# The head loop of sparse and local attention with the masks, the key norm and the rotation rebuilt, and the scores ahead of the turned probabilities on TensorE

### What does this kernel compute?

```python
S, NH, D, RATIO, TOPK, WIN = 1024, 16, 128, 4, 8, 128
q = apply_rope(rmsnorm(hidden @ Wq + bq, qn_w), pos)              # per head
ck = apply_rope(rmsnorm(entries @ Wk + bk, kn_w), block_ends)     # 256 compressed keys, one for all heads
cv = entries @ Wv + bv
sc = einsum('bhsd,bcd->bhsc', q, ck) * scale
sc = where(block_ends <= pos, sc, -1e30)
tv, ti = top_k(sc, TOPK)
sel = tv > -5e29
e = exp(tv - max(tv)) * sel
pw = e / maximum(sum(e), 1e-9)
ctx_sparse = einsum('bhsk,bhskd->bhsd', pw, cv[ti])
lk = apply_rope(rmsnorm(hidden @ Wlk + blk, kn_w), pos)           # per head
lv = hidden @ Wlv + blv
sl = q . (previous and own tile of lk) * scale, with -1e30 outside the window
ctx_local = softmax(sl) @ (previous and own tile of lv)
out = concat_heads((ctx_sparse + ctx_local) * 0.5) @ Wo + bo
```

### What does the change do?

The mask matmul over all score columns goes; a matmul of 32 columns masks the compressed keys at the diagonal, and the near keys are masked by VectorE, which adds an f32 mask and takes the maximum in one instruction and writes the masked scores to SBUF. Score columns of compressed keys end at the tile's last visible key instead of at a multiple of 128. The query's normalization moves out of the rotation into the scale of the exponentials; the key's is a multiply on GpSimd. The rotation is two operations on queries and keys together, in the pair's own step instead of the next. The clamp of the sums is left to the first tile, and the factor 0.5 goes into a copy on ScalarE. On TensorE the scores of n-3 come directly after the turned queries and keys, ahead of the turned probabilities and the values. The diff, cut to its core:

```diff
--- before.py
+++ after.py
...
@@ -462,10 +464,14 @@
 
         def end_col(t):
 
-            return SPARSE + P * (((t + 1) * P // RATIO + P - 1) // P)
+            return SPARSE + (t + 1) * P // RATIO
 
         def blocks(t):
-            return range(first_col(t) // P, end_col(t) // P)
+            return range(first_col(t) // P, (end_col(t) + P - 1) // P)
+
+        def keys(t, b):
+
+            return min(P, end_col(t) - b * P)
 
         SPLIT = 4
         FINISH = 7
...
@@ -532,6 +538,22 @@
                         for j in range(2):
                             mm = nc.tensor.transpose(ps[:, FLIP, j * P:(j + 1) * P], turn[:, m % 2, j, :], ident[:])
                         mm.then_inc(flipped, 1)
+                    m = n - 3
+                    if live(m, first, last):
+
+                        t = m % T
+                        lo, hi = first_col(t), end_col(t)
+                        bank = SCORE + m % 2
+                        pe.wait_ge(flip_ready, i - 2)
+                        if m >= 2 or not first:
+                            pe.wait_ge(exp_ready, i - 4)
+                        q = qkT[:, m % KV_RING, 0, :]
+                        for b in range(lo // P, 2):
+                            nc.tensor.matmul(ps[:, bank, b * P:(b + 1) * P], q, qkT[:, (m - 1 + b) % KV_RING, 1, :],
+                                             start=True, stop=True)
+                        nc.tensor.matmul(ps[:, bank, SPARSE:hi], q, ckT[:, 0:hi - SPARSE], start=True, stop=False)
+                        nc.tensor.matmul(ps[:, bank, hi - P // RATIO:hi], identb[:], ends[:], start=False,
+                                         stop=True).then_inc(scores_done, 1)
...
@@ -550,26 +572,11 @@
                         if m >= 1 or not first:
                             pe.wait_ge(ctx_ready, i - 6)
                         for b in blocks(t):
-                            value = (qkv[:, (m - 1 + b) % V_RING, 2 * DA:3 * DA] if b < 2 else ckv[:, b - 2, DA:2 * DA])
-                            mm = nc.tensor.matmul(ps[:, CTX, 0:P], value, probsT[:, m % 2, b * P:(b + 1) * P],
+                            rows = keys(t, b)
+                            value = (qkv[:, (m - 1 + b) % V_RING, 2 * DA:3 * DA] if b < 2 else ckv[0:rows, b - 2, DA:2 * DA])
+                            mm = nc.tensor.matmul(ps[:, CTX, 0:P], value, probsT[0:rows, m % 2, b * P:(b + 1) * P],
                                                   start=(b == blocks(t)[0]), stop=(b == blocks(t)[-1]))
                         mm.then_inc(ctx_done, 1)
-                    m = n - 3
-                    if live(m, first, last):
-
-                        t = m % T
-                        lo, hi = first_col(t), end_col(t)
-                        bank = SCORE + m % 2
-                        pe.wait_ge(flip_ready, i - 2)
-                        if m >= 2 or not first:
-                            pe.wait_ge(exp_ready, i - 4)
-                        nc.tensor.matmul(ps[:, bank, lo:hi], identb[:], mask[:, t, lo:hi], start=True, stop=False)
-                        q = qkT[:, m % KV_RING, 0, :]
-                        for b in range(lo // P, 2):
-                            nc.tensor.matmul(ps[:, bank, b * P:(b + 1) * P], q, qkT[:, (m - 1 + b) % KV_RING, 1, :],
-                                             start=False, stop=False)
-                        nc.tensor.matmul(ps[:, bank, SPARSE:hi], q, ckT[:, 0:hi - SPARSE], start=False,
-                                         stop=True).then_inc(scores_done, 1)
...
         @block.vector
         def _(dve):
+            nc.vector.memset(probs[:], 0.0).then_inc(cleared, 1)
+            dve.wait_ge(cleared, 1)
             dve.wait_ge(tables_ready, 1)
+            dve.wait_ge(mask_in, 32)
...
@@ -607,20 +617,18 @@
                         dve.wait_ge(proj_done, i + 1)
                         nc.vector.tensor_tensor(qkv[:, n % V_RING, :], ps[:, PROJ + n % 2, 0:3 * DA], bias[:, n // T, :],
                                                 ALU.add).then_inc(qkv_ready, 1)
-                    m = n - 1
+                    m = n
                     if live(m, first, last):
 
-                        dve.wait_ge(rstd_ready, i)
-                        for j in range(2):
-                            r = rs[:, m % 2, j:j + 1]
-                            row = qkv[:, m % V_RING, j * DA:(j + 1) * DA]
-                            nc.vector.scalar_tensor_tensor(turn[:, m % 2, j, :], row, r, straight[:, j, m % T, :],
-                                                           ALU.mult, ALU.mult)
-                            ins = nc.vector.scalar_tensor_tensor(
-                                cross[:, m % 2, j, :].rearrange("p (b c) -> p b c", b=2),
-                                row[:, 0:ROT_A].rearrange("p (b c) -> p b c", b=2)[:, ::-1, :], r,
-                                crossed[:, j, m % T, :].rearrange("p (b c) -> p b c", b=2), ALU.mult, ALU.mult)
-                        ins.then_inc(rope_ready, 1)
+                        if m >= 2 or not first:
+                            dve.wait_ge(flipped, i - 1)
+                        dve.wait_ge(qkv_ready, i + 1)
+                        row = qkv[:, m % V_RING, 0:2 * DA].rearrange("p (j c) -> p j c", j=2)
+                        nc.vector.tensor_tensor(turn[:, m % 2], row, straight[:, :, m % T, :], ALU.mult)
+                        nc.vector.tensor_tensor(
+                            cross[:, m % 2].rearrange("p j (b c) -> p j b c", b=2),
+                            row[:, :, 0:ROT_A].rearrange("p j (b c) -> p j b c", b=2)[:, :, ::-1, :],
+                            crossed[:, :, m % T, :].rearrange("p j (b c) -> p j b c", b=2), ALU.mult).then_inc(rope_ready, 1)
                     m = n - 4
                     if live(m, first, last):
 
@@ -631,8 +639,11 @@
                                                        PICKED / 2, expo[:, m % 2, 0:wide], ALU.is_ge, ALU.mult,
                                                        accum_out=sums[:, m % 2, 1:2]).then_inc(picked, 1)
                         dve.wait_ge(picked, i - 3)
-                        nc.vector.tensor_scalar(sums[:, m % 2, :], sums[:, m % 2, :], 1e-9, 2.0, ALU.max, ALU.mult).then_inc(sums_ready, 1)
-                        dve.wait_ge(sums_ready, i - 3)
+                        if t == 0:
+                            nc.vector.tensor_scalar(sums[:, m % 2, :], sums[:, m % 2, :], 1e-9, 1.0, ALU.max, ALU.mult).then_inc(sums_ready, 1)
+                            dve.wait_ge(sums_ready, pair * 2 + m // T + 1)
+                        if live(n - 3, first, last):
+                            dve.wait_ge(scores_done, i - 2)
                         nc.vector.reciprocal(recip[:, m % 2, :], sums[:, m % 2, :]).then_inc(recip_ready, 1)
                     if splits(n, pair, first, last):
                         split_high(*splits(n, pair, first, last))
@@ -641,14 +652,19 @@
 
                         t = m % T
                         lo, hi, bank = first_col(t), end_col(t), SCORE + m % 2
-                        dve.wait_ge(scores_done, i - 2)
-                        nc.vector.tensor_reduce(negmax[:, m % 2, 0:1], ps[:, bank, lo:SPARSE], AX.X, ALU.max, negate=True)
-                        nc.vector.max(tops[:, m % 2, :], ps[:, bank, SPARSE:hi]).then_inc(tops_ready, 1)
+                        if not live(n - 4, first, last):
+                            dve.wait_ge(scores_done, i - 2)
+                        nc.vector.tensor_tensor_reduce(masked[:, m % 2, lo:SPARSE], ps[:, bank, lo:SPARSE], near[:, lo:SPARSE], 1.0,
+                                                       MASKED, ALU.add, ALU.max, tops[:, m % 2, 0:1])
+                        nc.vector.max(tops[:, m % 2, 1:9], ps[:, bank, SPARSE:hi]).then_inc(tops_ready, 1)
                         dve.wait_ge(tops_ready, i - 2)
-
-                        nc.vector.tensor_scalar(negmax[:, m % 2, 1:2], tops[:, m % 2, 0:1], -1.0, -MASKED * 1e-10,
-                                                ALU.mult, ALU.min)
-                        nc.vector.match_replace(marked[:, m % 2, 0:hi - SPARSE], tops[:, m % 2, :], ps[:, bank, SPARSE:hi],
+                        dve.wait_ge(rstd_ready, i - 2)
+                        nc.vector.tensor_scalar(negmax[:, m % 2, :], tops[:, m % 2, 0:2], rs[:, t, 0:1], -1.0,
+                                                ALU.mult, ALU.mult).then_inc(negated, 1)
+                        if t == 0:
+                            dve.wait_ge(negated, i - 2)
+                            nc.vector.tensor_scalar(negmax[:, m % 2, 1:2], negmax[:, m % 2, 1:2], -MASKED * 1e-10, None, ALU.min)
+                        nc.vector.match_replace(marked[:, m % 2, 0:hi - SPARSE], tops[:, m % 2, 1:9], ps[:, bank, SPARSE:hi],
                                                 PICKED).then_inc(stats_ready, 1)
 
             pair_of_heads(0, first=True)
@@ -681,17 +697,19 @@
             def pair_of_heads(pair, first=False, last=False):
```

(58 more changed lines are left out.)

### What did one profiled run look like?

How to read it: one execution, slowest core, us unless ns; L and a number is a source line. 1 busy time by engine, 2 the same in 40 slices (tenths; PEclk the granted TensorE clock), 3 DMA queues, 4 the chain that set the end, 5 groups by cost and what they waited for, 6 DMA issues and landing times. The chain is left out here.

```text
span 1537.6 us, 27483 instructions
## 1 busy us (share of the span) xinstructions
PE 1352.3 (88%) x9166; PEld 1009.2 (66%) x9166; DVE 971.4 (63%) x3022; ACT 886.0 (58%) x2570; POOL 492.7 (32%) x871
## 2 busy tenths in 40 slices
PE   2599999999999894995899999798797998899789
PEld 1499999999999771893544443586364765455466
DVE  4699999999999225335569994424166346677241
ACT  2289888898998202413367778333574414557631
POOL 3244544445444022452510000353022331123343
PEclk9799999999999996997869999998798889679999
DMA  4010000000100002100000000003000100000000
GB/s 174 4 32 17 17 29 15 31 15 15 31 16 1 1 0 88 70 1 7 1 2 1 2 2 2 1 1 100 0 2 1 42 8 0 2 2 3 2 1 28
DMA packets 20355, 29.51 MB, mean 19 GB/s; under 512 B 3984, under 2 KB 17056, under 8 KB 19872
## 3 DMA queue, kind: packets, MB, share of 16 engines
q1 hardware_dynamic: 20256, 28.23, 5.5%
HBM read 26.91 MB, written 1.05 MB: 18 GB/s over the span
## 5 line engine op out<-in xcount | busy, mean ns | idle before, releaser
L2114 ACT ACTIVATE arena<-ps 128x512 f32<-128x512 f32 (+3 forms) x384 | 184.9, 585 | 59.2 <-PE ps L1848 59.0
L1967 DVE TENSOR_REDUCE btlow<-ps 128x1 f32<-128x512 f32 x256 | 159.4, 684 | 43.9 <-PE ps L1839 43.9
L687 POOL TENSOR_TENSOR xn<-xn,h_cross 128x128 f32<-128x128 f32 x128 | 65.4, 511 | 186.2 <-DVE h_cross L619 186.2
L759 ACT ACTIVATE h_probs<-h_probs,h_recip 128x256 f32<-128x256 f32 (+1 forms) x256 | 108.3, 471 | 14.9 <-DVE h_recip L636 12.6
L694 POOL TENSOR_TENSOR h_rs<-h_ms,a_power 128x2 f32<-128x2 f32 x128 | 90.9, 710 | 10.0
L617 DVE SCALAR_TENSOR_TENSOR xn<-h_qkv,h_rs,arena 128x128 f32<-128x128 f32 x256 | 92.6, 362 | 2.3 <-POOL h_rs L694 2.3
L1839 PE MATMUL ps<-btst 48*128 48x512 f32 x256 | 82.1, 464 | 3.1 <-ACT btst L2077 0.8
L523 PE MATMUL ps<-a_wh,xl 128*128 128x384 f32 x256 | 83.2, 406 | 0.9 <-PEq L285 0.9
L542 PE MATMUL ps<-ident,h_probs 128*128 128x128 f32 x432 | 72.5, 283 | 12.7 <-ACT h_probs L759 11.6
L750 ACT ACTIVATE xn<-h_qkv 128x128 f32<-128x128 f32 x256 | 79.2, 326 | 4.5 <-DVE h_qkv L608 4.5
L733 ACT ACTIVATE h_probs<-ps,h_negmax 128x256 f32<-128x256 f32 (+1 forms) x128 | 59.1, 462 | 34.3 <-DVE xn L651 33.8
(11 more groups left out here) (412 smaller groups left out, 3661.0 us busy)
## 6 DMA issues: line engine op xcount, KB each, us to landing
a_w<-in_wqkv SPq DMA_DIRECT2D x16, 384.0 KB, 3.0
a_bias<-in_bqkv SPq DMA_DIRECT2D x16, 192.0 KB, 3.2
a_wo<-in_wo SPq DMA_DIRECT2D x1, 2048.0 KB, 11.5
f_raw<-in_w_gu SPq DMA_DIRECT2D x4, 512.0 KB, 9.9
i_gu<-in_wq_gu SPq DMA_DIRECT2D x1, 1408.0 KB, 5.9
arena<-in_b_win SPq DMA_DIRECT2D x1, 1280.0 KB, 6.9
x<-in_x SPq DMA_DIRECT2D x1, 1024.0 KB, 5.2
a_mask<-in_mask_a SPq DMA_DIRECT2D x1, 1024.0 KB, 8.3
```

The lines of the kernel that those rows point to most:

```text
L759: ins = nc.scalar.activation(probs[:, m % 2, c0:c1], probs[:, m % 2, c0:c1], ACT.Copy, scale=recip[:, m % 2, j:j + 1])
L1967: nc.vector.tensor_reduce(tops[:, h, t, c:c + 1], scores, AX.X, ALU.max).then_inc(piece_read, 1)
L2114: nc.scalar.activation(probs[b % PROBS][:, e, c0:BANK], ps[:, bank_of("st", i), c0:BANK], ACT.Exp, scale=float(DH) ** -0.5).then_inc(exp_r ...
```

### How long did it take before?

| what | value |
|---|---|
| time, median of 3 runs | 1535.11 us (1533.14 to 1536.61) |
| profiled execution, its own time | 1539.35 us |
| its span in the trace | 1537.6 us |
| TensorE (PE) busy | 1352.3 us, 88% |
| TensorE weight load (PEld) busy | 1009.2 us, 66% |
| VectorE (DVE) busy | 971.4 us, 63% |
| ScalarE (ACT) busy | 886.0 us, 58% |
| GpSimd (POOL) busy | 492.7 us, 32% |

### What did the forecast say?

The prediction took TensorE to bind the head loop, VectorE close behind. TensorE's 0.17 plus 0.08 us a step made 0.25, 32 us in 128 steps; less 5 us taken back, 27 us off 1535 gave 1508 us, range 1488 to 1523.

### What happened to the run time?

The kernel now needs 1.1% less time.

| kernel | time, median | ratio to the kernel before, 95% interval | one step of the head loop |
|---|---|---|---|
| before | 1535.11 us when forecast, 1535.86 us beside the changed one | | 3.444 us |
| changed | 1519.88 us (1516.37 to 1521.13) | 0.9893 [0.9871, 0.9914] | 3.302 us |

The kernel is 16 us, 1.1%, faster, by more than the noise (the interval of the ratio ends at 0.9914). The first and the last projection give the step; for the changed kernel the instruction view of that line says 55.5 to 474.9 us, and (474.9 - 55.5) / 127 = 3.302 us. The gain of 0.142 us a step is 18 us in 127 steps; the span in the trace went from 1537.6 to 1519.3 us.

A forecast was written before the change was run, and what follows sets the result against it.

The forecast's parts named there:

- TensorE binds, VectorE close behind: Head loop: TensorE, busy 393.5 of 400 us, is the binding engine; VectorE, at 384.0, is close behind it.
- TensorE loses 0.25 us a step, 32 us: Head loop: narrower mask and compressed-key matmuls take 0.25 us a step off TensorE, 32 us in 128 steps.
- 0.17 us for 400 mask columns less: TensorE's mask matmul, 432 columns in the mean to 32: at 0.42 ns a column, worth 0.17 us a step.
- 0.08 us for the compressed keys: TensorE's compressed-key matmul, two passes: 48 fewer columns in the mean are worth 0.08 us a step.
- VectorE at about 3.0 us and ScalarE little changed: Head loop, per step: VectorE falls to about 3.0 us; ScalarE has 3.1 us, little less afterwards, under TensorE's 3.2.
- The terms given for VectorE: VectorE's savings a step from clamp and rotation: an estimate of 0.27 plus 0.2 us, less 0.05 for the masked maximum.
- 5 us taken back for ScalarE's later copy of the turned probabilities: ScalarE's copy starts later with 0.1 us of slack, so 5 us of the 32 us gain are taken back.
- gives the scaling time to finish: TensorE's order: scores ahead of the turned probabilities give the scaling time to finish; no size given.
- The ring longer than a step: ScalarE's late copy, the exponentials and VectorE's next maximum close into a 3.6 us ring; kernel 1555 us; slower had chance 0.08.

### Why was the prediction right about the direction and wrong in the terms of its sum?

It forecast 1508 us, 27 less, in a range of 1488 to 1523, and faster at 0.87. The kernel took 1519.88 us, 15 to 16 less: in the range, but with little more than half of the gain.

**The main cause of the gain is the order on TensorE.** With the scores ahead of the turned probabilities, TensorE no longer waits for ScalarE's scaling of the probabilities that it is to turn: 14.8 us in 360 before (0.142 us a step), none after. That is the whole gain, as the step went from 3.444 to 3.302 us, 0.142 less. With the scores put back last the changed kernel waited 12.9 us in 360 again and took 1548.02 us, 28 more. The new order alone in the kernel before was not run.

**The main reason why the gain was 16 and not 27 us is that TensorE's own work did not fall** (3.302 us a step without its wait, before and after, to some 0.02 us). The narrower masks and keys saved some 0.18 us a step, and values matmuls on 32 or 64 key rows, which the forecast did not price, cost some 0.18 us a step.

- TensorE binds, VectorE close behind: half right. TensorE was busy 98.5% of the loop, but a share of busy time hides a wait: without its wait for the scaling its step was 3.302 us of the 3.444. The wait had no term in the sum.
- TensorE loses 0.25 us a step, 32 us: too much. The forecast took 0.17 us for 400 mask columns less; the matmul of 32 columns costs more than its columns, and 0.12 us went. With only this part changed in the kernel before, where the 32 columns stand ahead of the projections and cost 0.11 us, the time fell by 7 us, from 1535.29 to 1528.29. The forecast took 0.08 us for the compressed keys, and 0.06 went.
- What got shorter was left out. The last values matmul of a tile now reads 32, 64 or 96 key rows. On 32 or 64 rows a block costs TensorE 0.36 us more than on 96 or 128, in four of eight tiles. With all 128 rows read in the changed kernel it took 1504.47 us instead of 1519.88, with 0.186 us a step less of TensorE's own time; with short rows alone in the kernel before it took 1551.14 us instead of 1535.29. From both sides that is 15 to 16 us.
- That the time still fell into the range is in part luck: two terms with no price, 0.18 us for the short rows and 0.14 us for the wait, nearly cancel.
- VectorE at about 3.0 us and ScalarE little changed: right, 2.97 and 3.12 us a step. The terms given for VectorE add up to 0.42 us less, which is 2.89 us and not 3.0; 0.34 us went.
- 5 us taken back for ScalarE's later copy of the turned probabilities: wrong. That copy waited 6.7 us in 360, but TensorE lost nothing, as it was never idle.
- The order "gives the scaling time to finish": right, and the one step that carried the gain, but it had no term of its own. Why it does so is shown in part: late scores hold VectorE's reciprocal and maxima, and these hold ScalarE's exponentials and scaling. Moving VectorE's wait for the scores behind the reciprocal brought back only about 6 us of the 28. Some 8 us of the 28 are TensorE's own, as the matmul of 32 columns costs more ahead of the projections.
- The ring longer than a step, the forecast's way to 1555 us: it did not close. TensorE was busy 360.00 of 360 us, and 19 us came back when a matmul of the old mask's width was added.

The Trainium skill, on the page "TensorEngine Tiling (Array Packing)", counts a contraction of 64 rows or fewer as row tiling (section "When to Use Tiling") and says that changing the tiling mode drains TensorE (section "Key Properties"). By that rule, the trace agrees in where the cost lies: around matmuls on 32 and 64 rows, none at 96, and with weight loads that start only with their own matmul. That it is such a drain is argued from the page; the runs show the cost, not what the array does. The Trainium skill, on the page "TensorE: Matmul & The Clock Gate", says of the weight load, in its section "Step-by-step: what each phase is for", that its time goes with the columns and that the row count doesn't matter. For the length of the loads the trace nearly agrees: 182, 184, 191 and 192 ns on 32, 64, 96 and 128 rows. The 15 to 16 us come from when loads and matmuls start, not from how long a load takes.

### What carries over to other kernels?

Before you credit work taken off the busiest engine, take its waits out of the step: TensorE was busy 98.5% here, and 0.142 of its 3.444 us were still a wait, which turned out to be the whole gain. Measure what a matmul costs from start to start, in its place: 32 columns cost 0.06 or 0.11 us, depending on what follows, where their share of the wide matmul would have been about 0.01. List what an edit makes shorter as well as what it makes narrower: cutting a matmul's contraction rows to 96 saved nothing, and at 32 or 64 amid full ones it cost 0.3 to 0.4 us each time; zero the rest of the buffer once and read all rows instead. Put early on an engine's queue what starts the longest chain of other engines: the same instructions in another order differed by 28 us here.

### What did the runs show of the hardware that was not expected?

- Matmuls on 32 and 64 contraction rows between matmuls on 128: 0.95 us instead of 0.59 us for the same three blocks, 322 ns a record instead of 275, and no weight load pulled ahead on either side. From start to start the block costs 0.09 us more ahead of it, 0.10 between its two passes and 0.17 behind it.
- A bf16 matmul of 32 columns between f32 ones: 0.06 or 0.11 us instead of the 0.03 us from its own start to the next, as the next matmul's weight load is not hidden under it.
- The same VectorE operation of 128x128 in the rotation took from 277 to 1103 ns in the changed kernel, 486 in the median. With the scores last and VectorE's wait for them behind the reciprocal, one of them took 1.10 us in a step where GpSimd subtracted the halves of the weights at the same time (1.28 us), and 0.28 us in another. The traces settle what goes with it. In 100 to 460 us of the changed kernel 49 of these operations overlapped no GpSimd tensor operation and took 277 to 288 ns; 38 overlapped 0.34 us of GpSimd's key-norm multiply and took 485 to 493 ns; 21 overlapped 0.94 us of its subtraction and took 1089 to 1098 ns. What this costs the kernel was not tested; VectorE did not set the step there.

```profile
L628 DVE TENSOR_TENSOR h_cross<-h_qkv,a_crossed x128: 277/486/1103, 59.3 to 477.1; 128x128 f32<-128x128 f32 x128
```

```profile
325.88 1.28 POOL L693 TENSOR_TENSOR a_wl<-a_w,a_wh 128x384 fp32r<-128x384 f32 x1
...
326.20 1.10 DVE L628 TENSOR_TENSOR h_cross<-h_qkv,a_crossed 128x128 f32<-128x128 f32 x1
...
329.71 0.28 DVE L628 TENSOR_TENSOR h_cross<-h_qkv,a_crossed 128x128 f32<-128x128 f32 x1
```
